# One transpose for each mixed tile, and another order of the engines around Sinkhorn

## The diff under test

A mixed tile is transposed once, in float32 from `x1`, where its high and low parts were each transposed by a product with an identity. ScalarE rounds the transposed tile to the high part and copies it to `hT`; GpSimd subtracts the two for the low part. ScalarE's `sink_first` moves from the end of a quarter into the first group of `up` of the next, and its absorption from step 1 to step 4 of the second group. VectorE's `first` is split in three around the mixings of tiles 4 and 5, which are taken out of the Sinkhorn units 0 and 1; tiles 6 and 7 are mixed in these units, units 2 and 3 run alone, and LayerNorm steps stand elsewhere between the units. GpSimd splits the branch input in two and has another order of deviations, low parts and finishing. The diff, without the declarations of removed names:

```diff
--- before.py
+++ after.py
@@ -259,7 +256,7 @@
         PARTS = ((0, 0), (1, 0), (0, 1))
         GATES_AT = 2
         BRANCH_AT = 4
-        ABSORB_AT = 1
+        ABSORB_AT = 4
         Z = 4
         POST, SMX, XP, COEF, AB = 11, 2, 6, 3, 3
 
@@ -387,11 +384,12 @@
             inverse_rms(0, L0T, 1)
             diagonals(1)
 
-            def branch_input(q, par):
-
-                pool.wait_ge(smx_ok, q + 1)
-                hold()
-                for n in range(NS):
+            def branch_input(q, par, streams=range(NS)):
+
+                if 0 in streams:
+                    pool.wait_ge(smx_ok, q + 1)
+                    hold()
+                for n in streams:
                     if n > 1:
                         pool.wait_ge(xp_st, XP * q + 2 * n - 1)
                         hold()
@@ -429,10 +427,11 @@
 
             def low_row(q, t):
 
-                pool.wait_ge(hi_ok, QT * q + t + 1)
+                n = QT * q + t
+                pool.wait_ge(X_ev, n + 1)
                 s = slice(t % GT * P, t % GT * P + P)
-                pool.tensor_tensor(x1rows[1][:, :, s], x1[:, t, :].rearrange("p (k n) -> p k n", k=KC),
-                                   x1rows[0][:, :, s], ALU.subtract).then_inc(lo_ok, 1)
+                pool.tensor_tensor(x1T[1][:, :, s], hT[:, t % 2, :, :], x1T[0][:, :, s],
+                                   ALU.subtract).then_inc(lo_ok, 1)
 
             def low_rows(q, g):
                 for t in range(g * GT, (g + 1) * GT):
@@ -487,22 +486,28 @@
                 inverse_deviation(n, 0)
                 add_beta(0)
                 finish(n, 0)
+                if more:
+                    branch_input(q + 1, 1 - par, range(0, 2))
                 inverse_deviation(n + 1, 1)
-                low_rows(q, 1)
                 add_beta(1)
                 finish(n + 1, 1)
+                inverse_deviation(n + 2, 2)
+                low_rows(q, 1)
                 if more:
-                    branch_input(q + 1, 1 - par)
-                for t in range(2, GT):
-                    inverse_deviation(n + t, t)
-                    add_beta(t)
-                    finish(n + t, t)
+                    branch_input(q + 1, 1 - par, range(2, NS))
+                add_beta(2)
+                finish(n + 2, 2)
+                inverse_deviation(n + 3, 3)
+                add_beta(3)
+                finish(n + 3, 3)
                 if prepares:
                     diagonals(q + 2)
                 for t in range(GT, QT):
                     add_beta(t)
                 inverse_deviation(n + 4, 4)
+                finish(n + 4, 4)
                 inverse_deviation(n + 5, 5)
+                finish(n + 5, 5)
                 for t in range(GT):
                     ahead(t)
                     if more and not prepares and t:
@@ -515,10 +520,9 @@
                     inverse_rms(q + 2, RING + LOOPT * (q + 1), 0)
                     inverse_rms(q + 2, RING + LOOPT * (q + 1), 1)
                 inverse_deviation(n + 6, 6)
-                finish(n + 4, 4)
+                finish(n + 6, 6)
                 inverse_deviation(n + 7, 7)
-                for t in range(GT + 1, QT):
-                    finish(n + t, t)
+                finish(n + 7, 7)
 
             with pool.Fori(0, NQ - 2) as q:
                 quarter(q, q % 2, True, True)
@@ -661,16 +665,17 @@
 
             def rows(q, g, j):
 
-                n = 2 * (QT * q + g * GT + j)
+                n = QT * q + g * GT + j
                 if j == 0:
                     pe.wait_ge(U_ev, 2 + NG * IC * q + g * IC)
-                for part in range(2):
-                    pe.wait_ge((hi_ok, lo_ok)[part], QT * q + g * GT + j + 1)
-                    if not isinstance(n, int) or n:
-                        pe.wait_ge(X_ev, n + part - 1)
-                    for k in range(KC):
-                        i = mm(UB[part][:, k * P:(k + 1) * P], x1rows[part][:, k, j * P:(j + 1) * P], plus[:, :], True, True)
-                    i.then_inc(X_ps, 1)
+                pe.wait_ge(mixed, n + 1)
+                pe.wait_ge(mixed3, n + 1)
+                if j > 1:
+                    pe.wait_ge(X_ev, n - 1)
+                for k in range(KC):
+                    i = nc.tensor.transpose(UB[j % 2][:, k * P:(k + 1) * P], x1[:, g * GT + j, k * P:(k + 1) * P],
+                                            ident[:, :])
+                i.then_inc(X_ps, 1)
 
             def quarter(q, ring, more, prepares):
 
@@ -678,11 +683,11 @@
                 def up(g, c):
                     n = g * IC + c
                     if c == 0:
-                        pe.wait_ge(X_ev, 2 * (QT * q + (g + 1) * GT) - 1)
+                        pe.wait_ge(X_ev, QT * q + (g + 1) * GT)
                     pe.wait_ge(U_ev, NG * IC * q + n + 1)
                     for m, (a, x) in enumerate(PARTS):
                         if c == 0 and x == 1:
-                            pe.wait_ge(X_ev, 2 * (QT * q + (g + 1) * GT))
+                            pe.wait_ge(lo_ok, QT * q + (g + 1) * GT)
                         for k in range(KC):
                             i = mm(UB[c % 2][:, :], w1[a][:, k, c * P:(c + 1) * P], x1T[x][:, k, :],
                                    m + k == 0, m + k == KC + 1)
@@ -813,31 +817,20 @@
                     act.wait_ge(post, POST * (q - 1) + 1)
                 copy(lgr[:, :, :], lgp).then_inc(lg_rd, 1)
 
-            def high_row(q, t):
-
-                act.wait_ge(mixed, QT * q + t + 1)
-                act.wait_ge(mixed3, QT * q + t + 1)
-                s = slice(t % GT * P, t % GT * P + P)
-                copy(x1rows[0][:, :, s], x1[:, t, :].rearrange("p (k n) -> p k n", k=KC)).then_inc(hi_ok, 1)
-
-            def high_rows(q, g):
-                for t in range(g * GT, (g + 1) * GT):
-                    high_row(q, t)
-
             def parts(q, g, j):
 
-                for part in range(2):
-                    act.wait_ge(X_ps, 2 * (QT * q + g * GT + j) + 2)
-                    copy(x1T[part][:, :, j * P:(j + 1) * P],
-                         UB[part][:, :].rearrange("p (k n) -> p k n", k=KC)).then_inc(X_ev, 1)
-
-            def high_rows_and_parts(q, g):
-
+                n = QT * q + g * GT + j
+                act.wait_ge(X_ps, n + 1)
+                rows = UB[j % 2][:, :].rearrange("p (k n) -> p k n", k=KC)
+                s = slice(j * P, (j + 1) * P)
+                copy(x1T[0][:, :, s], rows)
+                if j > 1:
+                    act.wait_ge(lo_ok, n - 1)
+                copy(hT[:, j % 2, :, :], rows).then_inc(X_ev, 1)
+
+            def parts_of(q, g):
                 for j in range(GT):
-                    high_row(q, g * GT + j)
-                    if j:
-                        parts(q, g, j - 1)
-                parts(q, g, GT - 1)
+                    parts(q, g, j)
 
             def branch_T(ring, n):
                 for g in range(NG):
@@ -860,6 +853,8 @@
             def sink_first(q):
                 sink(q, 1, soft[:, :, :, :], soft[:, :, :, :], ACT.Exp)
                 sink(q, 2, kt[:, :, :, :], lzr[:, :, :, :], ACT.Exp)
+
+            def sink_kernel(q):
                 sink(q, 3, kep, lz[:, :, :, :], ACT.Exp)
 
             def sink_absorb(q):
@@ -867,6 +862,7 @@
                 sink(q, 5, kep, lz[:, :, :, :], ACT.Exp)
 
             sink_first(0)
+            sink_kernel(0)
             for l in range(LC):
                 out_of(N_G1 + l, gT[:, 0, l, :], PB[(N_G1 + l) % 4][:, :])
             for n, use in enumerate(SPLIT):
@@ -895,6 +891,10 @@
                         if c == GATES_AT:
                             act.wait_ge(gate_ps, NG * q + g + 1)
                             copy(gts, RB[0:2 * NE, :]).then_inc(gT_ok, 1)
+                        if more and (g, c) == (0, 2):
+                            sink_first(q + 1)
+                        if more and (g, c) == (0, 4):
+                            sink_kernel(q + 1)
                         if more and (g, c) == (1, ABSORB_AT):
                             sink_absorb(q + 1)
                         if more and (g, c) == (1, BRANCH_AT):
@@ -912,19 +912,11 @@
                         nc.scalar.activation(rts[:, t % 2, :], RB[:, :], ACT.Copy,
                                              scale=rw[:, g, j:j + 1]).then_inc(rt_ok, 1)
                     if g == 0:
-                        high_rows(q, 1)
-                        for j in range(GT):
-                            parts(q, 1, j)
-                if prepares:
-                    high_rows(q + 1, 0)
-                    for j in range(GT):
-                        parts(q + 1, 0, j)
-                    sink_first(q + 2)
-                elif more:
-                    high_rows_and_parts(q + 1, 0)
-
-            high_rows_and_parts(0, 0)
-            sink_first(1)
+                        parts_of(q, 1)
+                if more:
+                    parts_of(q + 1, 0)
+
+            parts_of(0, 0)
             with act.Fori(0, NQ - 2) as q:
```

(99 more changed lines are left out.)

## The computation

```python
# layer 0: h = x @ W[condition]; then, per row, 4 streams of 128
x_norm = h * rsqrt(mean(h * h) + eps)
H_res  = sinkhorn_log(x_norm @ W_res.T + base, iters=50, tau=0.1)     # 4 x 4
H_pre, H_post = softmax(x_norm @ W_pre.T + ..), softmax(x_norm @ W_post.T + ..)
H_res = (1 - g) * I + g * H_res
y = einsum('btnc,btn->btc', h_streams, H_pre) @ W_branch
x1 = x + einsum('btij,btjc->btic', H_res, h_streams) + y * H_post     # "mixing"
# layer 1: hidden = x1 @ w_eff.T (w_eff: quantized weight + LoRA)
r = topk(hidden @ gate_w, 2).sum()                                    # "routing"
shared = relu(hidden @ up_w) ** 2 @ down_w
routed = ((hidden @ fc1_w) @ expert_w * r) @ fc2_w
out = x1 + layernorm(shared + routed) * gamma + beta
```

## The kernel as it stood

| | before |
|---|---|
| median time | 862.03 us |
| profiled execution: own time / span | 863.98 / 862.3 us |
| granted TensorE clock, mean | 0.934 |
| TensorE (PE) busy | 734.9 us (85%) |
| VectorE (DVE) busy | 702.2 us (81%) |
| GpSimd (POOL) busy | 426.7 us (49%) |
| ScalarE (ACT) busy | 250.6 us (29%) |
| chain that ended last | DVE 37%, PE 36%, issue 21% |

### Profiler output for the unedited kernel

The page is one execution under the profiler, slowest core; times in us unless marked ns, Lnnn a source line. Parts: engine busy times, 40 slices in busy tenths (PEclk is TensorE's granted clock), DMA queues, the critical chain, the costliest instruction groups (busy, mean ns, idle before and its releaser), DMA issues.

```text
span 862.3 us, 14026 instructions
## 1 busy us (share of the span) xinstructions
PE 734.9 (85%) x2938; PEld 491.3 (57%) x2938; DVE 702.2 (81%) x3157; ACT 250.6 (29%) x476; POOL 426.7 (49%) x546
## 2 busy tenths in 40 slices
PE   5888988028999999869999999699999779899993
PEld 3763456026756757546567575475685437556751
DVE  7899999999997999889989998899989996821013
ACT  2251345013313415323134163230341023213300
POOL 3123364267049706691398056922890459457005
PEclk9998999557999999989999999899999959999998
DMA  8211042000030100030121000200010002001001
GB/s 249 93 36 64 0 145 76 0 0 1 2 110 26 62 1 2 1 98 0 39 96 61 1 0 0 99 1 13 26 62 2 1 1 98 1 12 38 1 0 49
DMA packets 20200, 33.80 MB, mean 39 GB/s; under 512 B 3976, under 2 KB 5128, under 8 KB 20128
## 3 DMA queue, kind: packets, MB, share of 16 engines
q1 hardware_dynamic: 20128, 33.06, 11.5%
HBM read 24.66 MB, written 8.39 MB: 38 GB/s over the span
## 4 chain that ended last, share of the span: by engine, by line
DVE 37%; PE 36%; issue 21%; DVEq 3%; ACT 1%; POOL 1%; DMA 0%; POOLq 0%; ACTq 0%
PE sb L531 17%; DVE x L1121 10%; PE ub L531 9%; PE rb L531 8%; DVE uv L1150 5%; DVE red L1149 3%; DVE uv L1145 3%; DVE red L1143 2%; DVE kt L1141 2%; DVE kt L1147 2%; DVEq L1157 2%; DVE bst L1227 1%; DVE z L1225 1%; PE tb L531 1%; DVE lz L1095 0%
## 5 line engine op out<-in xcount | busy, mean ns | idle before, releaser
L531 PE MATMUL sb<-dn,rT 128*128 128x512 f32 x512 | 233.9, 604 | 0.0
L1121 DVE SCALAR_TENSOR_TENSOR x<-h,coef,x 128x128 f32<-128x128 f32 x384 | 164.8, 474 | 5.4 <-issue 4.7
L360 POOL TENSOR_TENSOR held<-none 128x1 f32<-128x1 f32 x84 | 18.8, 224 | 297.0 <-DVE mv L1230 229.8
L531 PEld LDWEIGHTS sb<-dn,rT 128*128 128x128 f32 x512 | 96.7, 192 | 101.1 <-issue 98.6
L531 PE MATMUL ub<-x1T_hi,w_hi 128*128 128x512 f32 x256 | 74.2, 413 | 19.3 <-ACT rT L892 13.4
L1149 DVE TENSOR_REDUCE red<-kt 128x16 f32<-128x64 f32 (+1 forms) x356 | 82.4, 267 | 2.5 <-DVE red L1149 0.9
L531 PE MATMUL ub<-plus,x1T_lo 128*128 128x128 f32 x128 | 30.2, 364 | 58.2 <-ACT x1T_lo L765 29.3
L912 ACT ACTIVATE rts<-rb,rw 128x512 f32<-128x512 f32 x32 | 22.0, 687 | 186.7 <-PE rb L531 186.7
L1225 DVE TENSOR_TENSOR z<-sb,rts 128x512 f32<-128x512 f32 x32 | 21.5, 672 | 65.2 <-issue 45.4
L1150 DVE RECIPROCAL uv<-red 128x16 f32<-128x16 f32 (+1 forms) x356 | 71.7, 239 | 1.6
L1145 DVE RECIPROCAL uv<-red 128x16 f32<-128x16 f32 (+1 forms) x356 | 71.7, 239 | 0.0
(11 more groups left out here) (197 smaller groups left out, 1383.6 us busy)
## 6 DMA issues: line engine op xcount, KB each, us to landing
xin<-in_x_dram SPq DMA_DIRECT2D x32, 256.0 KB, 5.0
x<-in_x_dram SPq DMA_DIRECT2D x32, 256.0 KB, 2.7
out_dram<-x SPq DMA_DIRECT2D x32, 256.0 KB, 2.0
dn<-in_L_ffn_up_w_dram SPq DMA_DIRECT2D x1, 2048.0 KB, 10.1
dn<-in_L_ffn_down_w_dram SPq DMA_DIRECT2D x1, 2048.0 KB, 10.4
h<-in_L_cond_weight_dram SPq DMA_DIRECT2D x1, 1024.0 KB, 8.7
z<-in_L_ffn_fc_w_dram SPq DMA_DIRECT2D x2, 512.0 KB, 7.7
rT<-in_L_cond_weights_dram SPq DMA_DIRECT2D x4, 64.0 KB, 4.7
```

What stands on the lines that cost most here:

```text
L531: return nc.tensor.matmul(o, lhsT=l, rhs=r, start=start, stop=stop)
L1121: v.scalar_tensor_tensor(xs, src, c, xs, ALU.mult, ALU.add).then_inc(mix, 1)
```

## Timing with the edit

Slower: a run takes 2.2% more time than it did.

The changed kernel takes 880.91 us (median of 4 runs, 878.92 to 884.04) against 861.58 us before: a ratio of 1.0218, 95% interval 1.0177 to 1.026: slower, clear of the noise, by about 2%. The profiled executions differ by 14.8 us of span, 877.1 against 862.3, and the table is of them, so it explains these 14.8 and not all of the 19 us between the medians. Its stages run from one VectorE event to the next; the starts come from VectorE's timelines of both kernels. `first` is the start of a Sinkhorn run; the one of the prologue, at about 69 us in both kernels, is not counted.

What follows compares the result with a forecast made beforehand. VectorE was taken to set the pace where the change acts. The terms summed as 862 + 10.5 + 3 - 3 - 4 = 868.5 us; the prediction was 868 us, slower, range 846 to 884 us.

Steps and rivals of the forecast that it cites:

- VectorE bounds the kernel where the change acts: Middle quarters: VectorE sets the pace, running the next quarter's Sinkhorn passes almost without a gap.
- the wait ahead of the absorption would be recovered: VectorE's wait for ScalarE before the absorption, 14.6 us in four times, goes away: 3.65 us recovered per quarter.
- two mixings outside their Sinkhorn units cost 7.1 us a quarter: Three quarters: two mixings and two units apart take 26.5 us of VectorE against 19.4 us interleaved, 7.1 us more each.
- the new wait for GpSimd: A quarter's seventh tile: GpSimd's deviation stands behind low parts awaiting transposes, +1 us a quarter, +3 us in all.
- the third quarter would lose as much as the others: Three quarters, the third included, each lose about +3.5 us for mixings less the recovered wait, and +1 us for GpSimd.
- The 7 us credited to the last quarter: Last quarter, without Sinkhorn: about 3 us saved by single transposes and earlier starts, 4 us by fewer tiles to finish.
- ScalarE's wait for the softmax input: Start of a quarter: 27.1 us in three times is removed, but TensorE then waits for VectorE's routing anyway.

## Review

### Why the prediction was right on the side and too low in size

The main cause of the measured 19 us: VectorE sets the pace in the quarters that run Sinkhorn, and the change makes it wait for inverse deviations that GpSimd computes too late, because in GpSimd's fixed order those of the second and fourth tile now stand behind the two halves of the branch input, and those of the seventh and eighth, as before, behind the inverse RMS. With three moves in GpSimd's order alone, which put deviations ahead of these, the kernel took 866.9 us instead of 880.9: 14 of the 19 us gone. (Beside those runs the kernel before took 864.1 us, not 861.6, so 2.8 us remain over it.)

The numbers below are of the traced second quarter, 372.2 to 546.6 us before and 383.7 to 568.0 us after, where nothing else is said.

- That VectorE bounds the kernel where the change acts held: TensorE waited 1.09 us for routing, and moves on GpSimd that touched no matmul gave 14 us.
- That the wait ahead of the absorption would be recovered held: 3.37 us became 0.32. Its price, 3.65 us a quarter, was a mean over four times, and one of them is the prologue's 0.32 us; the three quarters had 5.80, 3.37 and 5.06 us, and 0.32 us each is left of them.
- That two mixings outside their Sinkhorn units cost 7.1 us a quarter was too much. `first` to routing is 19.8 us, the iteration behind routing adds about 1.8 and the two units that now run alone take 5.4 and 5.5 us, together 32.5 against 29.3 before: about 3 us. The two mixings were sized at 7.3 us each beside a busy GpSimd; they took 8.3 and 4.7 us, since GpSimd had done its own part of the mixings 1.7 us after the second began. An iteration was sized at 1.98 us from a single one that held a short idle; three together took 5.4 to 5.5 us. Put back in the units, with routing kept early and the deviations first, the mixings shortened a middle quarter by 3.3 us, though not the whole run.
- The step that failed is the new wait for GpSimd, sized at +1 us a quarter and for the seventh tile only. It measured +8.9 us: 14.3 us of waits ahead of `normalise` against 5.4. The seventh tile's own wait grew by 1.9 us, from 3.69 to 5.59. The prediction looked at the low parts at the quarter's end and left out the second and fourth tile, with 3.13 and 3.23 us of new waits: there each half of the branch input, 6.2 and 9 us of GpSimd, was put ahead of a deviation of 0.9 us.
- These three terms, +8.9, +3 and -3.05 us, make up about 9 of the 9.9 us that this quarter lost.
- That the third quarter would lose as much as the others failed too: it lost 1.0 us. The waits ahead of `normalise` grew there by 9.1 us, but 4.7 us ahead of the absorption and 4.25 us ahead of the next mixings went away.
- The 7 us credited to the last quarter held: its stretch from routing to the end fell from 122.1 to 114.5 us, 4.6 of them behind the start of the last `norm` (4 were credited for the two tiles less to finish) and 3 ahead of it (3 were credited). What gave these 3 us is not shown: with the single transposes alone the stretch took 121.4 us, with the new orders alone 120.9.
- That ScalarE's wait for the softmax input was not worth much held: it fell from 27.1 to 19.5 us in the whole run (with 13.6 us of a new wait for the third exponential beside it), and no quarter with Sinkhorn in it got shorter.
- The forecast rise was 6 us, the measured one 19. That 868 us came within 13 us of the time is in part luck: 8 us a quarter too little for GpSimd was partly offset by some 4 us too much for the mixings and by the third quarter, which lost almost nothing.

The two halves of the change belong together. Single transposes in the old orders took 901.0 us and the new orders with the old transposes 901.3 us, both 37 us above the kernel before; together they cost 19. In the old orders the single transpose leaves GpSimd waiting up to 13.84 us for a transposed tile, with deviations behind it; in the new orders the two transposes leave TensorE waiting 10.43 us for a low part from GpSimd and 10.34 us for ScalarE.

Open: which of the three moves on GpSimd gave how much was not run apart, and the 2.8 us that remain over the kernel before with them are only read from the trace (about 6 us more in each of the first two quarters, and 7.5 us back behind the last quarter's first routing).

### What to carry to other kernels

On an engine that runs a fixed order, ask of each short step who waits for it: a 0.9 us deviation put behind 6.2 us of work that could come later cost VectorE 3.13 us, although the page shows GpSimd busy for only half of the span. When a transfer of work changes which engine produces an operand (here: low parts behind the transpose instead of ahead of it), the orders of the engines may have to change with it; here either part tried alone cost twice what both did. An order that gets a result out early, as routing here, can be worth more than the work that another order saves: with the two mixings back in the units and routing late, VectorE had 19 us less work, TensorE waited 44.7 us for routing instead of 3.7, and the kernel was 45 us slower.

### What the runs showed of the hardware

The same 15 mixing instructions took 8.3 us while GpSimd was busy for 8.0 of 8.4 us, and 4.7 us while it was busy for 1.6 of 4.8 us; `normalise` took 1.48 us while GpSimd added beta, and 0.54 us beside an idle GpSimd. So part of a longer wait can come back in the instruction behind it: at the seventh and eighth tile `normalise` took 1.48 and 1.50 us before and 0.54 and 0.55 us after. At the second and fourth tile nothing came back, 1.48 and 1.51 us behind the new waits. The Trainium skill, page "SBUF — State Buffer", section "Who interferes with whom", says that a VectorE instruction with two inputs in SBUF contends with a GpSimd instruction that reads SBUF; the mixings, which have two, agree by these numbers.

TensorE's granted clock fell after a wait. In windows of the change, 397.3 to 402.1 us, which begins as TensorE's wait of 3.86 us for ScalarE ends, was granted 0.50 (the lower level, 1.2 GHz), and 387.0 to 395.4 us before it 1.00, the upper level (us in all, then PE, PEld, DVE, ACT and POOL busy, clock, DMA share, GB/s):

```profile
387.00:395.40 8.40, 6.09 (x26) 4.42 (x24) 8.32 (x17) 2.54 (x5) 8.01 (x16) 1.00 0.10 30
397.30:402.10 4.80, 4.63 (x11) 3.71 (x12) 4.71 (x15) 1.86 (x4) 1.62 (x4) 0.50 0.00 2
```

Four matmuls took 2.08 us there against 1.20 us at full clock. The mean over the run went from 0.934 to 0.918; in this quarter the products behind still waited 1.09 us for VectorE's routing, so the slower stretch cost nothing there.
